# First attention unrolled over 32 pairs, edge search and ranks placed in earlier stages

**Trace summary.** How to read it: one execution, slowest core, us unless ns; L and a number is a source line. 1 busy time by engine, 2 the same in 40 slices (tenths; PEclk the granted TensorE clock), 3 DMA queues, 4 the chain that set the end, 5 groups by cost and what they waited for, 6 DMA issues and landing times. The chain is left out here.

```text
span 1628.1 us, 20749 instructions
## 1 busy us (share of the span) xinstructions
PE 1052.7 (65%) x6876; PEld 569.2 (35%) x6935; DVE 907.4 (56%) x2556; ACT 584.0 (36%) x1106; POOL 245.0 (15%) x275
## 2 busy tenths in 40 slices
PE   3926999600555760355448687738777689777896
PEld 1512555300111550233213464414554543244432
DVE  2364444399766847766264343557667545635553
ACT  0402333200999600000035333403333257534574
POOL 1012333100000057777000000000000000000000
PEclk7957999855555665555579786957778799889998
DMA  3500000100000011111000300020000000000001
GB/s 57 115 0 1 1 0 0 52 0 0 1 1 1 1 18 8 9 9 8 2 0 1 52 7 1 1 53 1 0 1 1 1 0 1 1 1 0 1 1 26
DMA packets 35529, 17.60 MB, mean 11 GB/s; under 512 B 29548, under 2 KB 34668, under 8 KB 34924
## 3 DMA queue, kind: packets, MB, share of 16 engines
q1 hardware_dynamic: 26776, 13.93, 4.1%
q0 software_dynamic: 4640, 1.48, 1.2%
q10 hardware_dynamic: 4020, 1.02, 0.4%
HBM read 14.96 MB, written 1.46 MB: 10 GB/s over the span
## 5 line engine op out<-in xcount | busy, mean ns | idle before, releaser
L2290 POOL DMA_INDIRECT es_gs<-g_table,e_psrc x144 | 146.6, 1018 | 43.8 <-issue 43.8
L2204 PE MATMUL k_pp<-k_moved,k_hot_q 128*128 128x288 f16 x168 | 66.8, 398 | 78.8 <-ACT k_moved L2229 78.1
L2433 PE MATMUL es_cp<-e_turned_hot 128*128 128x128 bf16 x272 | 67.3, 426 | 65.4 <-DVE e_turned_hot L2350 65.4
L2219 ACT ACTIVATE k_apart<-k_iota_s,k_minus_col 128x144 f16<-128x144 f16 x168 | 67.7, 404 | 96.5 <-PEq L2106 96.5
L117 PE MATMUL a_spare<-zeros 128*128 128x512 bf16 x258 | 81.0, 402 | 9.9 <-PEq L1241 6.2
L2229 ACT ACTIVATE k_moved<-k_apart,k_d,k_minus_d 128x144 f16<-128x144 f16 x168 | 83.3, 497 | 0.0
L2350 DVE TENSOR_SCALAR e_turned_hot<-es_digits 128x136 bf16<-128x136 bf16 x512 | 58.4, 205 | 33.5 <-PE es_cp L2433 33.5
L2412 ACT ACTIVATE es_vals<-es_e 128x48 f32<-128x48 f32 x12 | 2.9, 243 | 195.4 <-DVE es_e L2358 195.4
L1855 DVE SCALAR_TENSOR_TENSOR m_conv<-m_raw,m_cw,m_conv 128x504 f32<-128x504 f32 (+2 forms) x96 | 70.6, 735 | 3.4
L2433 PEld LDWEIGHTS es_cp<-e_turned_hot 128*128 128x128 bf16 x272 | 40.0, 149 | 91.2 <-DVE e_turned_hot L2350 66.0
L1407 POOL TENSOR_TENSOR a_km<-a_k,a_headrow 64x1024 f32<-64x1024 f32 x32 | 59.9, 1889 | 64.3 <-ACT a_k L1533 60.5
(11 more groups left out here) (677 smaller groups left out, 2485.1 us busy)
## 6 DMA issues: line engine op xcount, KB each, us to landing
a_tgt<-in_L_attn_edge_index SPq DMA_DIRECT2D x2, 2048.0 KB
es_gs<-g_table,e_psrc POOLq DMA_INDIRECT x144, 2.5
k_ends<-in_L_ffn_edge_index SPq DMA_DIRECT2D x2, 1024.0 KB
fd_wide<-m_bounce SPq DMA_DIRECT2D x2, 1024.0 KB, 9.5
L_w<-in_L_ffn_W SPq DMA_DIRECT2D x6, 256.0 KB, 4.5
out_dram<-H SPq DMA_DIRECT2D x2, 504.0 KB
c_xs<-in_x ACTq DMA_DIRECT2D x4, 250.0 KB
c_xs<-in_x SPq DMA_DIRECT2D x4, 250.0 KB
```

Source lines behind the costliest of these rows:

```text
L2204: pe.matmul(pp[:, 0:2 * SLOTS], hot_q[:, u, :], moved[:, u].rearrange("p k s -> p (k s)"), start=c == 0, stop=c == FIRST - 1).then_inc(sen ...
L2219: act.activation(apart[:, c % RING, :], iota_s[:, :], ACT.Square, bias=minus_col[:, c:c + 1]).then_inc(distant, 1)
L2290: pool.indirect_dma_start(out=gs[:, c, :], out_offset=None, in_=table, in_offset=bass.IndirectOffsetOnAxis(ap=psrc[:, c:c + 1], axis=0), b ...
L2433: last = pe.matmul(cp[:, 0:128], hot_l[:, 0, :, c], hot_l[:, 1, :, c], start=False, stop=False, skip_group_check=True)
```

**Starting point.**

| | us |
|---|---|
| median of 3 runs (1631.09 to 1638.88) | 1635.3 |
| the profiled execution: its own time / its span | 1629.85 / 1628.1 |
| PE busy / PE weight loads (PEld) | 1052.7 / 569.2 |
| DVE / ACT / POOL busy | 907.4 / 584.0 / 245.0 |
| token mixer: last store of its result (DVE) begins | at 90.01 |
| key bias and layer norm: last DVE operation | at 131.51 |
| attention: first maximum / last addition to the stream (DVE) | at 149.62 / 314.09 |
| edge search, ranks: first DVE operation / the loop of 168 steps begins | at 315.51 / 408.75 |

**Reference program.**

```python
# first attention: inputs
B, N, D, E = (1, 1024, 64, 16384); H = 8
# first graph layer (a GAT over 262144 edges), then 4 experts
src = jnp.concatenate([edge_index[0], loops])
dst = jnp.concatenate([edge_index[1], loops])
a_src = (h * att_src).sum(-1)
a_dst = (h * att_dst).sum(-1)
e = jax.nn.leaky_relu(a_src[src] + a_dst[dst], negative_slope=0.2)
e_max = jax.ops.segment_max(e, dst, num_segments=M)
ee = jnp.exp(e - e_max[dst])
denom = jax.ops.segment_sum(ee, dst, num_segments=M)
alpha = ee / (denom[dst] + 1e-16)
msg = h[src] * alpha[:, :, None]
agg = jax.ops.segment_sum(msg, dst, num_segments=M).reshape(M, HEADS * NUM_EXPERTS) + b_gat
```

**Change tried.** The edge ends are loaded in the token mixer's block, between the pieces of the input, and half of the small loads go to the ScalarE queue. `edge_search` (selection, taking apart, one-hot comparison over 32 pairs, running count) runs on VectorE in that block; the copies, squares and stores that VectorE did there are now ScalarE's, and `core` is folded into the weight. `edge_bases` runs in `key_bias` after its own search, `edge_ranks` after its last copy; the sum over pairs is now five halving additions in place of one strided reduction. `edge_lists` keeps only the loop of 168 steps, where VectorE makes both marks, and the transposes; ScalarE's two activations per step are gone. The attention is unrolled: GpSimd no longer copies the pairs, TensorE transposes them from the normed stream two groups ahead, the first scores of a group are issued in the group before it, and output transposes and projection of a group run in the steps of the next. Buffers that the stages now share live longer.

```diff
@@ -1042,14 +1043,20 @@
 
         block = ctx.enter_context(nc.Block())
 
+        edges = chip.edges
+        found, listed = sem("found"), sem("edges")
+
         @block.sync
         def _(sp):
             with nc.allow_non_contiguous_dma(reason="small parameters, one to a partition"):
-                for dst, src in loads:
+                for dst, src in loads[0::2]:
                     sp.dma_start(dst, src).then_inc(small, 16)
             for n in range(1, TURNS * STREAMS, 2):
+                if n == 5:
+                    sp.dma_start(edges.ends[:, 0, :], a["L0_ffn_edge_index"][0].rearrange("(p w) -> p w", p=128)).then_inc(listed, 16)
                 sp.dma_start(*piece(n)).then_inc(arrived[n], 16)
             sp.wait_ge(small, SMALL)
+            sp.wait_ge(listed, 32)
             for n in range(TURNS * STREAMS):
                 sp.wait_ge(arrived[n], 16)
             if ahead:
...
         @block.scalar
         def _(act):
+            with nc.allow_non_contiguous_dma(reason="small parameters, one to a partition"):
+                for dst, src in loads[1::2]:
+                    act.dma_start(dst, src).then_inc(small, 16)
             for n in range(0, TURNS * STREAMS, 2):
+                if n == 4:
+                    act.dma_start(edges.ends[:, 1, :], a["L0_ffn_edge_index"][1].rearrange("(p w) -> p w", p=128)).then_inc(listed, 16)
                 act.dma_start(*piece(n)).then_inc(arrived[n], 16)
             act.wait_ge(small, SMALL)
             with act.Fori(0, TURNS) as it:
-                for step in range(1, 5):
+                for step in range(6):
                     for s in range(STREAMS):
                         act.wait_ge(made[s], it * PE_STEPS + step + 1)
                         p = pp[s][step % 2]
-                        if step == 4:
+                        if step == 0:
+                            act.copy(z[:, s, 0, :], p[:, 0:N]).then_inc(fed[s], 1)
+                        elif step == 5:
+                            act.copy(chip.H[:, bass.ds((it * STREAMS + s) * SEQ, SEQ), :],
+                                     p[:, 0:SEQ * D].rearrange("p (i d) -> p i d", d=D)).then_inc(fed[s], 1)
+                        elif step == 4:
                             act.activation(z5[:, s].rearrange("t q b d -> t (q b d)"), p[0:T_IN, :], ACT.Tanh).then_inc(fed[s], 1)
                         elif step == 2:
                             act.activation(z[:, s, 0, :], p[:, 0:N], ACT.Tanh, bias=bias[:, 1:2]).then_inc(bent[s], 1)
                         else:
                             act.activation(z[:, s, 1, :], p[:, 0:N], ACT.Tanh,
                                            bias=bias[:, 0:1] if step == 1 else bias[:, 2:3]).then_inc(fed[s], 1)
+                    if step == 2:
+                        for s in range(STREAMS):
+                            act.wait_ge(bent[s], it + 1)
+                            act.activation(z[:, s, 0, :], z[:, s, 0, :], ACT.Square).then_inc(fed[s], 1)
...
         @block.vector
         def _(dve):
             chain = Chain(dve, own)
 
-            def bring(it):
-                for s in range(STREAMS):
-                    dve.wait_ge(made[s], it * PE_STEPS + 1)
-                    dve.tensor_copy(z[:, s, 0, :], pp[s][0][:, 0:N]).then_inc(fed[s], 1)
-
...
-            bring(0)
             dve.wait_ge(small, SMALL)
+            chain.link(dve.scalar_tensor_tensor(core[:, :], core[:, :], -1.0, core[:, :], ALU.mult, ALU.max))
+            chain.link(dve.tensor_scalar(raw[:, 2, :], raw[:, 2, :], core[:, 0:1], None, ALU.mult))
             for h in range(2):
                 r = slice(h * D, (h + 1) * D)
                 dve.tensor_copy(w[r, :, r], raw[r, :, :]).then_inc(armed, 1)
-            chain.link(dve.scalar_tensor_tensor(core[:, :], core[:, :], -1.0, core[:, :], ALU.mult, ALU.max))
             dve.wait_ge(eyes, 2)
             cols = band[:, 0, 0:T]
             for k in range(TAPS):
@@ -1161,12 +1165,8 @@
                                                ALU.mult, ALU.add)
                 chain.link(ins)
             dve.tensor_copy(band[:, 1, ROWS:ROWS + T], cols).then_inc(banded, 1)
-            squares(0)
             selectors(nc, chip, dve, sem("sel"), sel_rows)
-            store(0)
-            bring(1)
-            squares(1)
-            store(1)
+            edge_search(dve, Chain(dve, found), chip, edges, listed)
...
+            dve.wait_ge(before_us, 1)
+            edge_bases(dve, ranks, edges, px)
             dve.wait_ge(folded, 16)
             dve.wait_ge(done, 1)
...
@@ -1318,9 +1328,12 @@
             dve.tensor_scalar(eb[:, :], keep[:, :], found[:, 0:1], None, ALU.add).then_inc(done, 1)
             dve.wait_ge(fed, 3)
             dve.tensor_copy(ebt[:, :], cp[0:HEADS, 0:ROWS]).then_inc(done, 1)
+            edge_ranks(dve, ranks, edges)
 
...
+            pe.wait_ge(before, 2)
+            pe.matmul(px[:, 0:PAIRS], edges.before[:, :], edges.cnt[:, :], start=True, stop=True).then_inc(before_us, 1)
             pe.wait_ge(fetched, 16)
             pe.wait_ge(counted, 5)
             pe.transpose(ap_[0:ATTR + 1, 0:ROWS], attr[:, :], chip.ident[0:ROWS, 0:ROWS]).then_inc(fed, 1)
...
+            for g in range(GROUPS):
+                for i in range(g * PER + 2, min(g * PER + PER + 2, GROUPS * PER)):
+                    build(i)
 
         @block.tensor
         def _(pe):
-            def project(g, v):
+            def turn(g):
+                if g:
+                    pe.wait_ge(tr.kept, g)
+                if g >= 3:
+                    pe.wait_ge(added, g - 2)
+                for k in range(PER):
+                    last = pe.transpose(tr.tp[:, k * 128:(k + 1) * 128], chip.X[:, g * PER + k, :], chip.ident[:, :])
+                last.then_inc(tr.turned, 1)
+
+            def project(g):
 
                 pe.wait_ge(tr.kept, g + 1)
-                pe.wait_ge(moved, 2 * g)
-                pe.wait_ge(valued, g)
...
-            def group(g, v, last=False):
-                flip(g, 0)
-                scores(g, v, 2)
-                mix(g, v, 0)
-                if not last:
-                    tr.turn(pe, g + 1)
-                flip(g, 1)
-                scores(g, v, 3)
-                mix(g, v, 1)
-                flip(g, 2)
-                if not last:
-                    pe.wait_ge(added, g)
-                    project(g + 1, 1 - v)
-                mix(g, v, 2)
-                flip(g, 3)
-                mix(g, v, 3)
-                if not last:
-                    scores(g + 1, 1 - v, 0)
-                    scores(g + 1, 1 - v, 1)
-                close(g)
-
             warm(pe, chip, spare, 8)
             pe.wait_ge(masks, 8)
             pe.wait_ge(tr.ones, 1)
-            tr.turn(pe, 0)
+            turn(0)
             warm(pe, chip, spare, 2)
-            project(0, 0)
+            project(0)
+            turn(1)
             warm(pe, chip, spare, 14)
-            scores(0, 0, 0)
-            scores(0, 0, 1)
-            with pe.Fori(0, GROUPS // 2 - 1) as it:
-                group(2 * it, 0)
-                group(2 * it + 1, 1)
-            group(GROUPS - 2, 0)
-            group(GROUPS - 1, 1, last=True)
+            scores(0)
+            scores(1)
+            for g in range(GROUPS):
+                i, last_one = g * PER, g + 1 == GROUPS
+                flip(i)
+                scores(i + 2)
+                mix(i)
+                if not last_one:
+                    project(g + 1)
+                flip(i + 1)
+                scores(i + 3)
+                mix(i + 1)
+                if g:
+                    turn_out(g - 1)
+                flip(i + 2)
+                if g:
+                    close(g - 1)
+                if not last_one:
+                    scores(i + 4)
+                mix(i + 2)
+                flip(i + 3)
+                if g + 2 < GROUPS:
+                    turn(g + 2)
+                if not last_one:
+                    scores(i + 5)
+                mix(i + 3)
+            turn_out(GROUPS - 1)
+            close(GROUPS - 1)
...
+            def total(i):
+                dve.wait_ge(exped, i + 1)
+                dve.tensor_reduce(den[:, i // PER % 2, i % PER, :], e[:, i % 2], AX_X, ALU.add).then_inc(summed, 1)
+
+            def add(g):
+                dve.wait_ge(closed, g + 1)
+                h = chip.H[:, g * PER:(g + 1) * PER, :]
+                dve.tensor_tensor(h, h, kp[:, 0:PER * D].rearrange("p (k d) -> p k d", k=PER), ALU.add).then_inc(added, 1)
+
+            dve.wait_ge(masks, 8)
+            values(0)
+            centre(0)
+            centre(1)
+            for g in range(GROUPS):
+                i, last_one = g * PER, g + 1 == GROUPS
+                total(i)
+                centre(i + 2)
+                if not last_one:
+                    values(g + 1)
+                total(i + 1)
+                centre(i + 3)
+                total(i + 2)
+                if not last_one:
+                    centre(i + 4)
```

(208 more changed lines are left out.)

277 lines of the change are left out of this document (61 added, 216 removed).

**Effect.** New time over old: 0.9342, so faster.

The changed kernel took 1523.66 us (median of 3 runs, 1519.97 to 1539.04) against 1635.3 before: a ratio of 0.9342, 95% interval 0.9237 to 0.9448. Timed again in five rounds it was 1530.89 us beside 1631.44 us of the kernel before, a ratio of 0.9406 (0.9364 to 0.9448), which is the better estimate, about 97 us less. (The quotient of these two medians is 0.9384, 101 us less, inside the interval.) The 17 runs of the kernel before that stand beside it lie between 1616.88 and 1641.61 us. The profiled execution has a span of 1518.2 us where before had 1628.1.

What follows compares the result with a forecast made beforehand. Bounds: VectorE alone between attention and loop, TensorE in the attention, ScalarE's mark in the loop. Terms: -92 + 4 + 14 - 12 - 12 = -98 us from 1635.3, so 1537 us, range 1515 to 1560.

Steps and rivals of the forecast that it cites:

- the first term: Between attention and the 168 steps: the 94 us of VectorE working alone go, except three short iotas, about 92 us less.
- The 94 us leave their place, less short iotas: -92.: Between attention and loop: VectorE's lone stretch moves elsewhere, three short iotas remain ahead of the loop, about 92 us less.
- The search ends the token mixer, +4.: Token mixer: VectorE's search starts at about 37 us, ends near 94 where the stage ended at about 90.4; 4 us more.
- Bases +4 in the key bias, ranks +10 behind it.: Key bias: bases add about 4 us; after its last copy, ranks of about 15 us, some 5 hidden by DMA, add 10.
- The loop, -12.: Loop of 168 steps: VectorE's three marks replace waiting for ScalarE's, a step about 0.61 us instead of 0.70; 12 us less.
- The attention, -12.: Attention: only TensorE's idle time can go, 10.7 us in six groups, so about 12 us less over eight.
- strongest way to a slower kernel: Token mixer held up by loads, search and ScalarE: 1614 us; slower needs more, like half-clock attention, about 1700; chance 0.02.

**Why the prediction was right, and where its terms were off.**

The prediction said 1537 us from five terms, -98 us in sum; the kernel took 1523.66 us at first and 1530.89 us when timed again, against 1635.3 and 1631.44 before. The main cause of the outcome is the first term: selecting and ranking the edges no longer lies open between the attention and the loop of 168 steps. It took 94.66 us there, with VectorE alone at work and TensorE busy for 0.21 us, and 2.06 us are left. Of this, 56 us of search moved into the token mixer, where ScalarE had taken over VectorE's copies, squares and stores, and 21 us of bases and ranks moved into and behind the key bias. With the search put in a block of its own behind the token mixer, the rest unchanged, the kernel took 1592.0 us in place of 1530.9, and the trace showed 56.6 us more at exactly that place. So most of the gain is overlap. The other 15 us are saved outright: 7.1 us in which VectorE waited for the edge ends, 2.8 us of passes over the keys, and 4.9 us of the ranks, whose strided sum of 10.58 us became five additions of 6.35.

- **The 94 us leave their place, less short iotas: -92.** Right: -92.6 us in the first profile, and the same in every run with this change. VectorE waited 1.64 us for the iotas, then began.
- **The search ends the token mixer, +4.** The size came near in the first profile (+3.15 us), the mechanism was wrong. The edge ends landed at 35.4 us and the search ended at 91.6, near the predicted 37 and 94, but ScalarE's last store set the end, at 93.58. ScalarE, which had taken over VectorE's copies, issued loads until 37.6 us and made its first copy at 39.08, where VectorE's last of these copies had started at 34.07 before; TensorE's first matmul with the weights came at 39.80 in place of 35.50. The term was also too small. The same kernel ended the stage at 99.95 us (+9.5) in its second profile, with TensorE at 0.62 of full clock between 63 and 72 us where the first had 1.00. Over the profiles, the old token mixer ended at 87.49 and 90.43, the new one, with its loads as in the diff and the search in it, at 93.58, 94.74, 99.95 and 100.95, 8 us later on average. With the search taken out, it ended at 95.81, so this lateness is not the search's. The Trainium skill says in "DMA: Bandwidth & Descriptors", section "Issuing engines are not separate DMA queues", that DMAs started by ScalarE, SyncE or GpSimd run on the same 16 DMA engines and interleave. The trace agrees: with both edge loads on SyncE's queue ScalarE's issuing ended at 37.9 in place of 37.6 us. The same section of the Trainium skill also calls the time to initiate a DMA usually small relative to the DMA itself; here four input pieces behind the edges held ScalarE for 25.64 us, and the measurement decides.
- **Bases +4 in the key bias, ranks +10 behind it.** Right. The key bias grew by 4.5 us and the time from its last copy to the attention by 9.65 (6.11 to 15.76), with 0.7 us more at its entry: 14.8 us in all against 14. The ranks took 15.08 us, and 5.4 of them lay in the wait for the bias DMA, which was there before.
- **The loop, -12.** The mechanism was right, the size too small. The pace had been ScalarE's pair of activations and became VectorE's three marks; a step fell from 0.707 to 0.620 us, and 168 times that is 14.6 us, the measured difference. The prediction's own 0.70 and 0.61 would have given 15; it wrote 12. With ScalarE's marks put back the loop took 118.77 us, against 118.79 in the kernel before.
- **The attention, -12.** Right in kind, mis-sized by rounding down: 10.7 us of idle time in six groups is 14.3 in eight, and the stage lost 14.4 us. The new function leaves TensorE no idle time between 186 and 300 us (114.00 of 114.00 us busy, though 43.7 of them with warm-up matmuls on zeros, as 41.2 of 127 were before); what it removed were waits of the output projection (0.8 us a group) and of the mix for ScalarE's copies. Put back alone, the old attention took 176.41 us in the new surroundings; alone in the kernel before, the new one took 163.05. No cost of the unrolled code shows.

Part of the near hit is luck. The token mixer's lateness was put too small, by 4 us on average, and the savings of the loop and the attention too small by 5 us together, and the two errors work against each other.

The terms measured in the first profile: -92.6 + 3.15 + 14.8 - 14.6 - 14.4 = -103.6 us. In the second profile of the same kernel, with the token mixer at +9.5, they are -97.2. The span of the first fell by 109.9 us, and the other 6.3 us lie in stages that the change doesn't touch. The logits of the capacity layer alone took 8.6 us less (14.6 in place of 23.2), as TensorE ran at half clock there in the profile of the kernel before (0.50) and at 0.91 in the first of the changed; other stages gave some of it back. Half clock hit that layer in three of the eight profiles: throughout in the kernel before, and for a part of it (0.62 on average) in the changed kernel with the old attention and in the one with both edge loads on one queue. In the other five, two of them of the changed kernel and one of the kernel before with the new attention, the clock was 0.90 to 1.00. What decides it was not found; the stages behind the loop, with one and the same code, took 1067 to 1082 us over the eight.

The prediction's strongest way to a slower kernel had two parts. That the loads and ScalarE's new work hold up the token mixer did happen, at 3 to 10 us. The loss that slower needed beyond that, such as the attention at half clock, did not: the attention ran at 1.00 between 186 and 300 us.

**What to carry to other kernels.**

A stretch in which one engine works alone on data that the layers in between don't need can be worth nearly its whole length: find an earlier stage where that engine is idle for as long, and charge only what sticks out (56 us were moved, 3 to 10 us of lateness came back, and not from the engine that took the work). After moving work off an engine, look at who took its old work, and at what that engine's own queue still has to issue before it may begin. Multiply a saving per step out before rounding it: both small savings here were read rightly and then written too small.

**What the runs showed of the hardware.**

- An engine that issues DMAs is held while it does. ScalarE's four input pieces of 250 KB took 13.09 us to issue in the kernel before, and 25.64 us when SyncE's queue had issued 2 MB of other loads ahead of the last ones; its first compute instruction came right behind.
- The granted clock of TensorE differs between executions of one program in the same stretch (0.62 and 1.00 between 63 and 72 us). The end of the token mixer came 6.4 us later in the execution with the lower clock. Stages of the same code outside the token mixer and the layers behind the loop repeated to 1.4 us over the profiles, while two executions of the changed kernel differed by 10.4 us in the whole, and 17 of the kernel before by up to 24.7.
- VectorE's search took 55.9 us alone and 55.9 to 57.8 us in the five profiles in which it ran beside the token mixer, with TensorE busy in 46.6 and ScalarE in 32.4 of the 52 us from 38 to 90 in the first. Where it took longer, single operations were longer while GpSimd ran a copy: in the second profile of the changed kernel one of 128x168 took 0.70 us (67.95) as GpSimd's copy ran from 67.86 to 68.47, and 0.33 us (68.42) in the first, where no copy ran. GpSimd's copy can be the one that suffers: with both edge loads on SyncE's queue one took 2.67 us in place of 0.61, beside an operation of VectorE of 2.58.
